# Second layer of a two-layer transformer block: another order on each engine, one addition moved from GpSimd to VectorE, epsilons added by a product

## The edit

- TensorE: Q and K products of a batch wait for the last SiLU of the batch before; V's product stands right behind them; the next batch's tokens are turned behind the KV product; the weighed queries are turned into bank 7 instead of bank 2.
- VectorE: adds the gathered expert results to X; of the token scales only the maxima are taken before the second head sums are read, the rest and the units come behind KV; `scale_half(0)` stands before the second weights.
- ScalarE: takes the next tokens' copy before the copy of the weighed queries, the tokens' absolute values between the two sigmoids, and the second half's absolute values before the second copy of hidden units; one small SiLU stands ahead of the batch's first.
- GpSimd: adds the first layer's bias to X under the attention, and no longer adds expert results or epsilons; the epsilons come from a product with a constant matrix, accumulated with the head sums.

```diff
 # attention_phase, GpSimd
             place_tokens(nc, pool, g)
+            for n in range(NB):
+                tiles = slice(n * TPB, (n + 1) * TPB)
+                nc.gpsimd.tensor_tensor(X[:, tiles, :], X[:, tiles, :],
+                                        g['brow'][:, 0, :].unsqueeze(1).to_broadcast([P, TPB, D]), ALU.add).then_inc(x_biased, 1)
...
 # second_layer_phase, GpSimd
-            def add_first_layer(n):
...
-                nc.gpsimd.tensor_tensor(YG[:, :, :], YG[:, :, :],
-                                        brow[:, 0, :].unsqueeze(1).to_broadcast([P, TPB, D]), ALU.add).then_inc(x1_done, 1)
-                pool.wait_ge(x1_done, 2 * n + 1)
-                nc.gpsimd.tensor_tensor(X[:, tiles, :], X[:, tiles, :], YG[:, :, :], ALU.add).then_inc(x1_done, 1)
...
-            def add_eps(n):
...
 # TensorE
             def head_sums(cols, k, done):
-                for a, x in enumerate((QE, KE)):
+                wide = Ms[:, k:k + 2, :].unsqueeze(2).to_broadcast([P, 2, TPB, H])
+                nc.tensor.matmul(PS[:, 3, cols], eps_wide[:, :], wide, start=True, stop=False)
+                for a, x in enumerate((QF, KF)):
...
             def turn_hidden(m, t):
+                if t == 0:
+                    pe.wait_ge(qs_copied, m + 1)
...
             def body(n, m):
-                if n is not None:
-                    pe.wait_ge(normed, n + 1)
-                    turn4(1, lambda t: XN[:, 0, t, :]).then_inc(xt_turned, 1)
-                if m is not None:
-                    turn_hidden(m, 0)
+                if n == 0:
+                    turn_tokens(0)
                 if n is not None:
                     pe.wait_ge(xt_copied, n + 1)
-                    wait(pe, qs_copied, n)
+                    wait(pe, silu_done, TPB * n)
                     # Q and K products, then (moved here) V's with its bias
...
+                if m is not None:
+                    turn_hidden(m, 0)
+                    output(m, 0)
...
                     # behind the KV product
+                    if n + 1 < N:
+                        turn_tokens(n + 1)
                     up_product(n, 3)
                     pe.wait_ge(q_scaled, n + 1)
-                    pe.wait_ge(silu_done, TPB * n + TPB)
-                    turn4(2, lambda t: QS[:, t, :]).then_inc(qs_turned, 1)
+                    turn4(7, lambda t: QS[:, t, :]).then_inc(qs_turned, 1)
 # ScalarE
+                    if n > 0:
+                        abs_tokens(n)                  # between the sigmoids of Q and K
...
+                    abs_hidden(m, 1)
                     copy_hidden(m, 1)
-                    abs_hidden(m, 1)
+                if n is not None:
+                    nc.scalar.activation(idle[:, :], ones[:, 0:1], ACT.Silu)
...
+                    if l is not None:
+                        copy_tokens(l)
                     act.wait_ge(qs_turned, n + 1)
 # VectorE
                     hidden(0)
+                if l is not None:
+                    add_first_layer()                  # x = YG + x
...
                     hidden(1)
+                    scale_half(0, n, early_step)
                     # second weights
-                    scale_half(0, n, early_step)
                 if l is not None:
                     normalise()
+                    token_step(nc.vector.tensor_reduce(token_scales[:, 0, :], xn, AX.X, ALU.max, apply_absolute_value=True))
...
-                if l is not None:
-                    fp4_scales(nc, token_step, xn, token_scales)
                     # values weighed, hidden units, queries weighed, KV; the tokens' units stood before the queries
-                if l is not None:
-                    fp4_units(nc, xn, token_scales, XQ[:, :, :], tokens, t_units)
...
+                if l is not None:
+                    fp4_inverses(nc, token_step, token_scales)
+                    fp4_units(nc, xn, token_scales, XQ[:, :, :], tokens, t_units)
                     quantize(0, n, early_step)
```

More of the change, by code:

```diff
@@ L152, in fp4_scales, with fp4_inverses @@
 def fp4_scales(nc, step, x, small):
+    step(nc.vector.tensor_reduce(small[:, 0, :], x, AX.X, ALU.max, apply_absolute_value=True))
+    fp4_inverses(nc, step, small)
+def fp4_inverses(nc, step, small):
     amax, scale, inv = (small[:, k, :] for k in range(3))
-    step(nc.vector.tensor_reduce(amax, x, AX.X, ALU.max, apply_absolute_value=True))
     step(nc.vector.tensor_scalar(scale, amax, 1.0 / 6.0, 1e-12, ALU.mult, ALU.max))
@@ L737, in attention_phase @@
         'mx_made', 'mx_read', 'mx_high', 'mx_split', 'm_turned', 'm_copied', 'm_placed'))
-    scattered = sem("c_scattered")
+    scattered, x_biased = sem("c_scattered"), sem("c_x_biased")
     s_made, exp_done, pv_done, o_copied, o_turned, inverted, o_scaled = (sem("c_" + n) for n in (
@@ L998, in add_output @@
                 dve.wait_ge(y_made, n + 1)
+                dve.wait_ge(x_biased, n + 1)
                 x = X[:, ds(n * TPB, TPB), :]
@@ L1061, in second_layer_phase @@
     KF = g['KF'][:, 0, :]
-    QE = g['QF'][:, 1, :]
-    KE = g['KF'][:, 1, :]
     ones = lay(P)
+    eps_wide = lay(P)
     sums = sb("d_sums", [P, 2])
@@ L1097, in second_layer_phase @@
     (made, tokens_stepped, flow_stepped, early_stepped, late_stepped, x1_done, mean, rooted, normed, bo_added, xt_turned,
-     xt_copied, projected, qk_sigmoid, eps_added, xq_done, xq_turned, xq_copied, first_weights, first_sums,
+     xt_copied, projected, qk_sigmoid, xq_done, xq_turned, xq_copied, first_weights, first_sums,
      inverted, feature_summed, second_weights, second_sums, clipped, sk_copied, alloc, exp_done, v_weighed,
@@ L1102, in second_layer_phase @@
          'made', 'tokens_stepped', 'flow_stepped', 'early_stepped', 'late_stepped', 'x1_done', 'mean', 'rooted', 'normed',
-         'bo_added', 'xt_turned', 'xt_copied', 'projected', 'qk_sigmoid', 'eps_added', 'xq_done', 'xq_turned',
+         'bo_added', 'xt_turned', 'xt_copied', 'projected', 'qk_sigmoid', 'xq_done', 'xq_turned',
          'xq_copied', 'first_weights', 'first_sums', 'inverted', 'feature_summed', 'second_weights',
@@ L1139, in gather @@
             def gather(n):
-                waits_apart(pool, g['begun'], (slots_copied, n + 1), (x1_done, 2 * n))
+                waits_apart(pool, g['begun'], (slots_copied, n + 1), (x1_done, n))
                 for t in range(TPB):
@@ L1146, in gather @@
                                             bounds_check=SLOTS - 1, oob_is_err=True).then_inc(gathered, 16)
-            def add_first_layer(n):
-                tiles = ds(n * TPB, TPB)
-                waits_apart(pool, g['begun'], (gathered, 16 * TPB * (n + 1)))
-                nc.gpsimd.tensor_tensor(YG[:, :, :], YG[:, :, :],
-                                        brow[:, 0, :].unsqueeze(1).to_broadcast([P, TPB, D]), ALU.add).then_inc(x1_done, 1)
-                pool.wait_ge(x1_done, 2 * n + 1)
-                nc.gpsimd.tensor_tensor(X[:, tiles, :], X[:, tiles, :], YG[:, :, :], ALU.add).then_inc(x1_done, 1)
             def tokens(n):
@@ L1166, in tokens @@
                                         brow[:, 1, :].unsqueeze(1).to_broadcast([P, TPB, D]), ALU.add).then_inc(bo_added, 1)
-            def add_eps(n):
[L1170 to L1173, removed]
             def body(n):
-                add_eps(n)
                 tokens(n + 1)
-                if not (isinstance(n, int) and n == N - 2):
+                if n < N - 2:
                     gather(n + 2)
-                    add_first_layer(n + 2)
             gather(0)
@@ L1194, in _ @@
             nc.gpsimd.memset(ones[:, :], 1.0).then_inc(made, 1)
+            nc.gpsimd.memset(eps_wide[:, :], EPS1).then_inc(made, 1)
             nc.gpsimd.memset(ones3[:, :], 1.0).then_inc(made, 1)
             nc.gpsimd.memset(bias3[:, :, :], 0.0).then_inc(made, 1)
-            add_first_layer(0)
             tokens(0)
             gather(1)
-            add_first_layer(1)
             body(0)
@@ L1203, in _ @@
                 body(n)
-            add_eps(N - 1)
         @block.tensor
@@ L1218, in head_sums @@
                         mm = nc.tensor.matmul(PS[:, 3, c:c + H], x[:, t * P:(t + 1) * P], Ms[:, k + a, :],
-                                              start=True, stop=True)
+                                              start=False, stop=(a == 1 and t == TPB - 1))
                 mm.then_inc(done, 1)
@@ L1264, in output, with turn_tokens @@
                     mm.then_inc(y_made, 1)
+            def turn_tokens(n):
+                pe.wait_ge(normed, n + 1)
+                turn4(1, lambda t: XN[:, 0, t, :]).then_inc(xt_turned, 1)
             def body(n, m):
-                if n is not None:
-                    pe.wait_ge(normed, n + 1)
-                    turn4(1, lambda t: XN[:, 0, t, :]).then_inc(xt_turned, 1)
-                if m is not None:
-                    turn_hidden(m, 0)
+                if n == 0:
+                    turn_tokens(0)
                 if n is not None:
```

(44 more changed lines are left out.)

## The computation

```python
xn = layernorm(x)
q, k, v = sigmoid(xn @ Wq.T + bq), sigmoid(xn @ Wk.T + bk), xn @ Wv.T + bv      # 16 heads of 8
sink_incoming   = 1 / einsum('nhld,nhd->nhl', q + EPS, k.sum(2) + EPS)
source_outgoing = 1 / einsum('nhld,nhd->nhl', k + EPS, q.sum(2) + EPS)
conserved_sink   = einsum('nhld,nhd->nhl', q + EPS, (k * source_outgoing[..., None]).sum(2) + EPS)
conserved_source = einsum('nhld,nhd->nhl', k + EPS, (q * sink_incoming[..., None]).sum(2) + EPS)
alloc = sigmoid(conserved_sink)
comp  = softmax(clip(conserved_source, -1, 1), -1) * l
kv  = einsum('nhld,nhlm->nhdm', k, v * comp[..., None])
out = einsum('nhld,nhdm->nhlm', q * sink_incoming[..., None], kv) * alloc[..., None]
x = x + out @ Wo.T + bo + fp4_linear(silu(fp4_linear(xn, w_gate)) * fp4_linear(xn, w_up), w_down)
# fp4_linear quantises its input in blocks of 16: scale = max|x| / 6, x / scale rounded to the FP4 grid
```

## Where the time went without the edit

| what | value |
| --- | --- |
| time, median of 3 (lowest to highest) | 813.76 us (811.84 to 814.8) |
| the profiled execution: time, span | 814.14 us, 812.4 us |
| TensorE busy over the span | 706.0 us (87%) |
| VectorE, ScalarE, GpSimd busy | 637.4, 487.1, 156.3 us |
| mean granted clock of TensorE | 0.927 of full speed |

### Profiler output for the unedited kernel

One profiled execution on the slowest core, in us unless ns is written; L12 is line 12 of the kernel. 1 busy time (PEld: TensorE's weight loads), 2 busy tenths in 40 slices (PEclk: granted clock), 3 DMA queues, 4 the chain that ended last, 5 costly groups with the idle time before them and its releaser, 6 DMA issues. The chain is left out here.

```text
span 812.4 us, 15017 instructions
## 1 busy us (share of the span) xinstructions
PE 706.0 (87%) x5473; PEld 395.3 (49%) x5473; DVE 637.4 (78%) x1340; ACT 487.1 (60%) x965; POOL 156.3 (19%) x191
## 2 busy tenths in 40 slices
PE   5969899999999999999998899954887797797795
PEld 3621223232332333332232899942675675675684
DVE  7779998999999899999970366415688888889864
ACT  4704787888878787878887344422354544554461
POOL 5707720000000000000000000036325425424100
PEclk9976999999999999999999999986698988998996
DMA  4662311111110111111000122210000000000000
GB/s 147 196 185 68 100 57 50 32 54 32 56 31 12 45 31 54 32 55 31 2 18 15 48 64 63 64 34 13 13 1 27 14 14 27 13 14 27 1 14 26
DMA packets 39545, 36.19 MB, mean 45 GB/s; under 512 B 5672, under 2 KB 35112, under 8 KB 39472
## 3 DMA queue, kind: packets, MB, share of 16 engines
q1 hardware_dynamic: 30816, 22.43, 9.1%
q10 hardware_dynamic: 6608, 8.61, 3.7%
q0 software_dynamic: 2048, 4.20, 1.7%
HBM read 19.09 MB, written 13.50 MB: 40 GB/s over the span
## 5 line engine op out<-in xcount | busy, mean ns | idle before, releaser
L970 DVE TENSOR_REDUCE c_MX<-PS 128x1 f32<-128x512 f32 x512 | 320.1, 679 | 25.8 <-PE PS L798 24.4
L943 ACT ACTIVATE PR<-PS 128x512 f32<-128x512 f32 x512 | 283.8, 601 | 81.9 <-PE PS L816 78.9
L798 PE MATMUL PS<-K,ARENA 48*128 48x512 bf16 x512 | 187.0, 400 | 18.9 <-DVE c_MX L970 13.1
L816 PE MATMUL PS<-ARENA,K 64*128 64x512 bf16 x512 | 180.1, 389 | 0.0
L829 PE MATMUL PS<-PR,VB 128*32 128x256 f32 x2048 | 164.7, 393 | 1.2 <-ACT PR L943 0.5
L798 PEld LDWEIGHTS PS<-K,ARENA 48*128 48x128 bf16 x512 | 44.7, 94 | 164.0 <-DVE c_MX L970 128.5
L1144 POOL DMA_INDIRECT WALL<-results_sorted,d_slots x32 | 37.0, 1155 | 440.0 <-DVE d_slots L1444 431.5
L829 PEld LDWEIGHTS PS<-PR,VB 128*32 128x32 f32 x2048 | 41.3, 108 | 48.9 <-issue 31.5
L589 PE MATMUL PS<-b_XBT,ARENA 128*128 128x128 f32 x468 | 60.3, 280 | 0.0
L589 PEld LDWEIGHTS PS<-b_XBT,ARENA 128*128 128x128 f32 x468 | 56.8, 196 | 0.1
L657 DVE TENSOR_TENSOR b_HT<-PS,b_SG 128x384 f32<-128x384 f32 x39 | 21.7, 558 | 37.4 <-PE PS L589 34.5
(11 more groups left out here) (224 smaller groups left out, 1091.5 us busy)
## 6 DMA issues: line engine op xcount, KB each, us to landing
WALL<-in_experts ACTq DMA_DIRECT2D x8, 576.0 KB, 3.7
qk_parts<-TURNS SPq DMA_DIRECT2D x8, 512.0 KB, 3.4
ARENA<-qk_parts SPq DMA_DIRECT2D x96, 32.0 KB
K<-qk_parts SPq DMA_DIRECT2D x48, 64.0 KB
tokens_sorted<-zeros ACTq DMA_DIRECT2D x1, 2496.0 KB, 11.5
b_XB<-tokens_sorted SPq DMA_DIRECT2D x39, 64.0 KB, 1.9
results_sorted<-b_YB SPq DMA_DIRECT2D x39, 64.0 KB, 1.5
VB<-V SPq DMA_DIRECT2D x8, 288.0 KB
```

Of the source, the lines that this page charges most:

```text
L798: nc.tensor.matmul(PS[:, k % TURNS, :], Q2[strip, par, r, j % PAIR, t * P:(t + 1) * P], K2[strip, par, r, :], start=True, stop=True).then_ ...
L816: nc.tensor.matmul(PS[:, SCB + k % TURNS, :], K2[strip, par, r, t * P:(t + 1) * P], Q2[strip, par, r, HEAD[i] % PAIR, :], start=True, stop ...
L943: nc.scalar.activation(PR[:, u % 2, HEAD[j], :], PS[:, SCB + k % TURNS, :], ACT.Exp, scale=float(HD) ** -0.5).then_inc(exp_done, 1)
L970: nc.vector.tensor_reduce(MX[:, r % 2, j, t:t + 1], PS[:, k % TURNS, :], AX.X, ALU.max, negate=True).then_inc(mx_read, 1)
```

## Expected

VectorE nearly alone sets the second layer's pace: 24.2 us of work plus some 2 us of waits, about 26.2 us a batch; 3.3 us saved times seven and a half batches, about 25 us, gives 789 us (779 to 801).

## Measured

Run time went down by 1.4%.

The changed kernel takes 801.57 us (median of 4, 800.96 to 801.67) beside 812.8 us for the kernel before: ratio 0.9862, 95% interval 0.9832 to 0.9892. That is 11.2 us faster, where 24 us were forecast; it lies just above the stated range.

What follows compares the result with a forecast made beforehand.

Steps and rivals of the forecast that it cites:

- GpSimd's two additions left VectorE's quantisation: Second layer, each batch: without GpSimd's overlapping additions 2.0 us of the chain vanish; VectorE's own addition gives back about 0.69.
- The bias additions under the attention: Second layer: the eight bias additions on GpSimd lie under the attention and cost nothing.
- The step that failed: Token turn, Q, K, V products move into TensorE's idle 4.2 us; VectorE's waits per batch fall from 4.0 to some 2 us.
- The second term that was off: Second layer: the saving of 3.3 us a batch counts seven and a half times, about 25 us.
- The way to the other side named beforehand: ScalarE's order holds hidden copies back, moved products release nothing earlier; 1.3 us stay per batch, eight batches: 824 us; slower 0.04.
- The three waits: VectorE's waits in a batch for absolute values, second head sums and the third up product: some 2 us together.

## Afterwards

### Why the prediction was too high in its gain

The forecast was 789 us (779 to 801), by a round of the second layer that shrinks to about 26.2 us: 2.0 us less since GpSimd's additions no longer disturb VectorE, 0.7 us more for VectorE's own addition, and VectorE's idle time cut from 4.0 to 2 us by the new order, all this in seven and a half rounds. Measured were 801.57 us and rounds of 28.1 us, 30.0 before (means of five rounds, 600.18 to 740.45 us and 602.47 to 752.55).

- **The main cause of the gain: GpSimd's two additions left VectorE's quantisation.** The step was right. The steps of 1.83 and 1.75 us went back to 0.89 and 0.68 us, VectorE's work to 24.1 us a round (24.2 forecast). With that part alone, in the old order, the kernel took 799.37 us (ratio 0.9864, interval 0.9783 to 0.9946; the whole change 0.9862); with the new order alone and GpSimd adding as before 813.81 us (ratio 1.0016), no gain. The Trainium skill, page "SBUF — State Buffer", section "SBUF: two separate sides", has a VectorE operation with two inputs in SBUF and a GpSimd operation that reads SBUF take turns at a shared pair of ports, the one that comes second blocked for the other's whole instruction; the trace agrees: a 0.89 us step with two such inputs that began during GpSimd's addition took 1.83 us.
- **The bias additions under the attention cost nothing measurable**, as forecast: the first statistics of the second layer begin at 552.33 us, 552.12 before.
- **The step that failed: that moving the token turn and the Q, K and V products ahead would cut VectorE's idle time to 2 us a round.** It came to 3.9 us, against 4.6 before (the same five rounds; the 4.0 us of the forecast came from one of the shorter rounds). In the old order the Q and K products ran while VectorE quantised the tokens and added the output to X; the first output product waits for that addition, since it writes the same bank. Moved ahead, they leave TensorE idle there for 0.97 and 2.18 us. The forecast counted what the moved products would release and not the gap that they would leave: its sum has no wait of TensorE for this addition, which stands behind the tokens' quantisation.
- **What that idle time cost was mostly clock, not the wait itself.** Behind it TensorE's granted clock fell to the lower of its two levels, 1.2 GHz (0.50 of full speed from 703.4 to 704.9 us, 0.60 on the mean to 706.4), and output product and token turn took about twice as long. The second head sums then kept VectorE waiting for 1.7 us, where 2 us had been counted for all its waits together. With products that nobody reads in the gap (2.6 us of 3.1) and nothing else changed, the clock was 1.00 in the six rounds from 599 us on, a round took 26.9 us, VectorE idled 2.9 us of it, and the kernel took 794.97 us (ratio 0.9792, interval 0.976 to 0.9823, apart from the changed kernel's 0.9832 to 0.9892). Seven rounds from 570 us on shortened by 6.8 us together (196.8 to 190.0), the kernel by 6.6. The Trainium skill, page "TensorE: Matmul & The Clock Gate", section "What's actually happening", says: "the default state is throttled, and activity releases the throttle"; these two runs agree. The forecast had no term for the clock, though its own rows showed 0.81 in the stretch where TensorE idled and 2.9 us for Q and K products that take 1.9 us in the changed kernel.
- **Moving the addition to X earlier does not by itself mend it:** 801.25 us. Its rounds at a clock of 1.00 took 26.75 us, so that taking the wait away as well is worth 0.2 us more than holding the clock; but where TensorE now idled (1.0 us ahead of the second output product among other places) the half level came in two rounds, on head sums and the products behind them, and they took 30.06 and 28.41 us. With three products that nobody reads in its gaps this kernel took 797.55 us and all six rounds 27.2 to 27.3 us.
- **The second term that was off: the saving came in six rounds, not in seven and a half.** From the first round's reciprocal to the seventh's 181.6 us passed before and 169.1 after (570.97 to 752.55 and 571.38 to 740.45), 12.5 us less; from there to the end 59.9 and 59.5 us. GpSimd's last addition began at 740.29 us, so the rounds behind it had nothing to give back. By these figures some 9 us of the missing 12 are the smaller saving of each round and some 3 us the count, an estimate.
- **The way to the other side named beforehand**, that the moved products release nothing, came true in its first half, by the addition to X and not by ScalarE's copies. Its price of 10 us did not: it left out the 2.0 us of each round that GpSimd's leaving gives back whatever the order.
- The rest of a round is 26.9 us measured at full clock beside 26.2 forecast. The three waits that the forecast had put at 2 us come to 1.9 us then (second head sums 1.25, absolute values 0.4, third up product 0.3, means of six rounds). The other 1.0 us of VectorE's idle time lies in no wait that the profile shows but in short gaps between its instructions; it was there before too, as a part of the 4.0 us, and the forecast put it at nothing.

What stays open: why the half level comes in some rounds and executions and not in others. With GpSimd's additions taken away and the old order kept, two executions took 794.3 and 794.9 us and two 803.8 and 805.7; where the low stretch lay in the longer ones was not traced. With the addition to X earlier, one of four took 793.98 us, at a mean clock of 0.949, and the others 800.85 to 802.63, at 0.937 to 0.939. The old order without GpSimd's additions and with TensorE's gaps filled was not tried, so what the new order is worth at full clock is not shown.

### What to carry to other kernels

When a wait is filled by moving work ahead, look at what the moved work had been hiding: here it covered VectorE's addition to X, and taking it away opened a new gap in front of the next dependent product. Read such a gap with the granted clock beside it, since the products behind it may take twice as long, and ask whether another engine waits for the slow stretch: the mean clock alone does not say it (here 0.94 in rounds of 27.4 and of 27.9 us). An elementwise operation on GpSimd should be priced with what it does to VectorE's instructions beside it: here two additions cost VectorE 2.0 us a round.

### What the runs showed of the hardware

- Products that nobody reads paid for themselves: 2.6 us of them in idle time made a round 1.0 us shorter (27.9 to 26.9); 5.2 us of them, past the gap's end, made it 0.3 us longer (28.24) at the same full clock.
- The clock can be at its half level where no other engine waits for it: with the additions off GpSimd and the old order a round had a mean clock of 0.94, as in the changed kernel, and took 27.4 us instead of 27.9. VectorE had no wait from 687 to 698 us around the low stretch (690 to 694 us), and TensorE waited 1.24 us for VectorE behind it. How much of the 0.5 us is due to that place, and how much to the order, is not shown.
- One and the same kernel, with the additions off GpSimd alone, spread over 11 us from execution to execution (794.3 to 805.7), its mean clock with it (0.942 to 0.931).
